# Attention scores from fp32 queries and keys on 32-row tiles, in place of bf16 thirds that pass through DRAM

**Profiler page.** One profiled execution on the slowest core, in us unless ns is written; L12 is line 12 of the kernel. 1 busy time (PEld: TensorE's weight loads), 2 busy tenths in 40 slices (PEclk: granted clock), 3 DMA queues, 4 the chain that ended last, 5 costly groups with the idle time before them and its releaser, 6 DMA issues. The chain is left out here.

```text
span 574.7 us, 5672 instructions; the slowest of 8 cores (563.9 to 574.7 us)
## 1 busy us (share of the span) xinstructions
PE 438.9 (76%) x1960; PEld 193.1 (34%) x1960; DVE 289.8 (50%) x541; ACT 214.1 (37%) x428; POOL 151.4 (26%) x166
## 2 busy tenths in 40 slices
PE   1498897933798785898897869358978877789885
PEld 1153352411333331343233424224534433234223
DVE  3435954724845673684667692431445434532340
ACT  2114313410254562664565454144322314242330
POOL 4191340400642312644542370330010010000000
PEclk9989999975877996997999895569667558797996
DMA  8920000391293166017600000000000000000001
GB/s 257 347 89 1 1 1 0 83 145 19 78 143 51 62 84 83 2 42 125 83 2 1 2 2 1 0 2 0 1 0 1 1 0 0 1 0 1 0 0 29
DMA packets 11773, 25.02 MB, mean 44 GB/s; under 512 B 3232, under 2 KB 9568, under 8 KB 11232
## 3 DMA queue, kind: packets, MB, share of 16 engines
q1 hardware_dynamic: 11504, 24.50, 20.8%
q10 hardware_dynamic: 240, 0.15, 0.1%
HBM read 19.38 MB, written 5.11 MB: 43 GB/s over the span
## 5 line engine op out<-in xcount | busy, mean ns | idle before, releaser
L1069 DVE TENSOR_REDUCE a_nmx<-a_s 128x2 f32<-128x768 f32 x96 | 89.8, 951 | 41.0 <-PE a_s L897 40.7
L1005 ACT ACTIVATE a_et<-a_st 128x384 f32<-128x384 f32 x192 | 84.3, 493 | 61.3 <-PE a_st L911 59.3
L1716 DVE TENSOR_TENSOR k_gw<-k_gl,k_w 128x768 f32<-128x768 f32 x32 | 30.5, 953 | 48.9 <-PE k_a L1472 38.5
L1661 ACT ACTIVATE k_gl<-k_l 128x768 f32<-128x768 f32 x36 | 29.1, 811 | 52.1 <-PE k_l L1578 52.1
L897 PE MATMUL a_s<-n_ke,n_qe 96*128 96x384 bf16 x96 | 27.6, 382 | 19.1 <-PEq L74 14.7
L1578 PE MATMUL k_l<-k_hTr,w 64*128 64x384 f32 x144 | 39.7, 611 | 1.6 <-ACT k_r1wTf L1616 1.6
L911 PE MATMUL a_st<-a_qe,a_ke 99*128 99x384 bf16 x96 | 28.9, 365 | 13.0 <-DMA a_qe<-a_nT 7.0
L911 PE MATMUL a_st<-n_qe,n_ke 99*128 99x384 bf16 x96 | 29.3, 366 | 5.2 <-ACT a_et L1005 4.0
L1472 PE MATMUL k_a<-k_gw,w 128*64 128x384 f32 x128 | 30.8, 566 | 0.0
L897 PE MATMUL a_s<-a_ke,a_qe 96*128 96x384 bf16 x96 | 25.5, 348 | 6.0 <-DMA a_ke<-n_scratch 3.4
L923 PE MATMUL a_av<-a_et,a_val 128*32 128x384 f32 x192 | 24.2, 585 | 0.5
(11 more groups left out here) (378 smaller groups left out, 799.9 us busy)
## 6 DMA issues: line engine op xcount, KB each, us to landing
n_scratch<-n_parts SPq DMA_DIRECT2D x16, 288.0 KB, 2.3
w<-pack_dram SPq DMA_DIRECT2D x1, 3920.0 KB, 31.3
n_qe<-n_scratch SPq DMA_DIRECT2D x12, 192.0 KB, 6.7
n_ke<-n_scratch SPq DMA_DIRECT2D x12, 192.0 KB, 11.0
a_qe<-n_scratch SPq DMA_DIRECT2D x12, 192.0 KB, 6.9
a_ke<-n_scratch SPq DMA_DIRECT2D x12, 192.0 KB, 13.4
x_r<-x_dram SPq DMA_DIRECT2D x1, 2048.0 KB, 10.9
t_x<-x_dram SPq DMA_DIRECT2D x1, 2048.0 KB, 19.6
```

The source lines that it names most:

```text
L1005: act.activation(ET[g % 2][:, 2 * a + m, j, :], st_ps[m][:, 0:L], ACT.Exp).then_inc(s["ex"], 1)
L1069: v.tensor_reduce(nmx[g % 4][:, ic, a, :], s_ps[t % 2][:, :, 0:L], AX_X, ALU.max, negate=True).then_inc(s["mx"], 1)
L1661: act.activation(gl[tile % 3][:, :, :], l_ps[at % 2][:, :, 0:L], ACT.Gelu).then_inc(s["l_used"], 1)
L1716: v.tensor_tensor(gw[e % 2][:, :, :], gl[(NE * n + e) % 3][:, :, :], w_ps[:, 0:L].unsqueeze(1).broadcast_to([128, 2, L]), ALU.mult).then_i ...
```

**Starting point.**

- time, median of 3 (lowest to highest): 577.93 us (574.23 to 578.24)
- profiled execution: its own time, span of the slowest core: 576.56 us, 574.7 us
- TensorE (PE), weight loads (PEld): 438.9 us (76%), 193.1 us (34%)
- VectorE (DVE), ScalarE (ACT), GpSimd (POOL): 289.8 us (50%), 214.1 us (37%), 151.4 us (26%)
- DMA: 25.02 MB, 11773 packets
- granted TensorE clock, mean of the core: 0.829

**Computes.**

```python
q = (x @ Wq).reshape(b, n, 2 * H, DH).transpose(0, 2, 1, 3) * DH ** -0.5   # H = 8, DH = 16, n = 384
k, v = jnp.split(x @ Wkv, 2, axis=-1)                                      # k like q; v in 8 heads of 32
attn = jax.nn.softmax(jnp.einsum('bhid,bhjd->bhij', q, k), axis=-1).reshape(b, H, 2, n, n)
out = jnp.einsum('bhij,bhjd->bhid', attn[:, :, 0] - lam * attn[:, :, 1], v)
# layer norm of each head's 32 outputs, a sigmoid gate, and x + out @ Wout
```

**Patch.** The projection weights are laid out so that one projection gives four score maps, 32 rows each (16 channels, one row for the shift, 15 zeros); 8 projections per image instead of 4. Queries and keys stay in SBUF as fp32. Row 16 of each key block is 1 and of each query block 0. The negated maxima go straight into column 16 of 32-wide blocks, a transpose puts them on that row, and VectorE adds the transposed block to the queries (`qS`), so that the shifted product subtracts them. Both score products contract over 32 rows; in one step the scores use one half of the 128 rows and the shifted scores the other (`1 - t % 2`). The scores run 8 units ahead instead of 14. All splits into parts, the DRAM scratch and the maxima's DMA are gone. The steps of the tasks are laid out anew (23 tasks per image instead of 19), and the first routing's norm is done later in the last image.

```diff
-    ("aqk", 512), ...
+    ("aqk", 1024), ...
-    front["qe"], front["ke"] = (sb(n, [KR, 16, L], BF16) for n in ("qe", "ke"))
+    front["qT"], front["kT"] = (sb(n, [128, QK, L]) for n in ("qT", "kT"))      # QK = 4
+        FRONT = [("ht", 0)] + [("qk", c) for c in range(2 * QK)] + [("vg", c) for c in range(NT)]
+        FRONT_AT = [(0,), (1,), (2, 3), (4,), (5, 6), (7,), (8, 9), (10, 11)]
-                store_parts(sp, front["parts"], front["scratch"], s["e_lo"], 0, in_dram, (0, 1, 2))
-                load_parts(sp, front["scratch"], front["qe"], front["ke"], in_dram, 0, s["e_qe"], 0, range(0, 3))
...
-                sp.wait_ge(s["e_qe"], 192)
-    AHEAD = 14
+    AHEAD = 8
-        FRAMES = [
-            {1: ("nt", 1), 4: ("vg", 1, 0), 5: ("vg", 1, 1), 6: ("vg", 1, 2), 7: ("nt", 2), 8: ("ht", 2), 9: ("ot", 0), 10: ("qk", 2, 0),
...
+        def frame(n):
+            tasks = {4: ("nt", GROUPS * n + 1), 10: ("nt", GROUPS * n + 2), 16: ("nt", GROUPS * n + 3),
+                     9: ("ot", GROUPS * n), 15: ("ot", GROUPS * n + 1), 21: ("ot", GROUPS * n + 2)}
+            if n + 1 < B:
+                tasks |= {22: ("nt", GROUPS * n + 4), 2: ("ht", n + 1), 17: ("vg", n + 1, 0), 18: ("vg", n + 1, 1), 19: ("vg", n + 1, 2)}
+                tasks |= {u: ("qk", n + 1, c) for c, u in enumerate((5, 6, 7, 8, 11, 12, 13, 14))}
...
+        PRIMING = {7: ("nt", 0)}
+        def unit_of_shifted(t):
+            return t // U, t // ROWS, (t % ROWS) // 2, 1 - t % 2
                 def scores(t):
-                    if t % U == 0 and n >= 1:
-                        pe.wait_ge(s["qe"], 192 * n)
+                    if t % ROWS == 0 and n >= 1:
+                        pe.wait_ge(s["qk"], 2 * QK * (n - 1) + 2 * c + 2)
                     if t >= 2:
                         pe.wait_ge(s["mx"], t - 1)
                     for m in range(2):
-                        mm = pe.matmul(s_ps[t % 2][:, m, 0:L], qe[n % 2][0:96, 2 * hd + m, 128 * ic:128 * ic + 128], ke[n % 2][0:96, 2 * hd + m, :],
+                        rows = slice(ROW * (2 * a + m), ROW * (2 * a + m) + ROW)
+                        mm = pe.matmul(s_ps[t % 2][:, m, 0:L], qT[n % 2][rows, c, 128 * ic:128 * ic + 128], kT[n % 2][rows, c, :],
                 def shifted_scores(t):
-                        pe.wait_ge(s["nx"], 16 * g + 16)
+                        pe.wait_ge(s["qs"], g + 1)
                     for m in range(2):
                         if t >= 1:
                             pe.wait_ge(s["ex"], 2 * t + m - 1)
-                        pe.matmul(st_ps[m][:, 0:L], ke[n % 2][:, 2 * hd + m, 128 * j:128 * j + 128], qe[n % 2][:, 2 * hd + m, :],
+                        pe.matmul(st_ps[m][:, 0:L], kT[n % 2][rows, c, 128 * j:128 * j + 128], qS[g % 2][rows, :],
                     if name == "nt":
-                        pe.wait_ge(s["nlo"], m + 1)
-                            mm = pe.matmul(misc[0:12, 128 * j:128 * j + 128], np_[m % 2][:, j].rearrange("p a b -> p (a b)"), identb[:, :],
+                        pe.wait_ge(s["mx"], ROWS * m + ROWS)
+                            mm = pe.transpose(misc[:, 128 * j:128 * j + 128], nmx[m % 2][:, j].rearrange("p a b -> p (a b)"), W("ident"))
...
# ScalarE
-                        act.mul(parts[:, c, 0, :], misc[:, 0:L], DH ** -0.5 if c < 2 else 1.0).then_inc(s["hi"], 1)
+                        act.mul((kT if c % 2 else qT)[m % 2][:, c // 2, :], misc[:, 0:L], 1.0 if c % 2 else DH ** -0.5).then_inc(s["qk"], 1)
-                        act.copy(nT[m % 2][:, :], misc[0:12, 0:L]).then_inc(s["nT"], 1)
-                        act.dma_start(qe[m // GROUPS % 2][96:KR, Q * (m % GROUPS):Q * (m % GROUPS) + Q, :], nT[m % 2][:, :]).then_inc(s["nx"], 16)
# VectorE
-                    v.tensor_reduce(nmx[g % 4][:, ic, a, :], s_ps[t % 2][:, :, 0:L], AX_X, ALU.max, negate=True).then_inc(s["mx"], 1)
+                    v.tensor_reduce(nmx[g % 2][:, ic, 2 * a:2 * a + 2, DH], s_ps[t % 2][:, :, 0:L], AX_X, ALU.max, negate=True).then_inc(s["mx"], 1)
-                        v.scalar_tensor_tensor(rest[c % 2][:, :], misc[:, 0:L], DH ** -0.5 if c < 2 else 1.0, parts[:, c, 0, :],
-                                               ALU.mult, ALU.subtract).then_inc(s["rest"], 1)
+                    if name == "nt":
+                        v.tensor_tensor(qS[m % 2][:, :], misc[:, 0:L], qT[m // GROUPS % 2][:, m % GROUPS, :], ALU.add).then_inc(s["qs"], 1)
```

More of the change, by code:

```diff
@@ L86, in _ @@
             sp.wait_ge(stored, 16)
-Q_PARTS, K_PARTS = (0, 0, 0, 1, 1, 2), (0, 1, 2, 0, 1, 0)
-KR = 96 + 3
+QK, ROW = HEADS // 2, 32
 def front_buffers(nc, ctx):
@@ L100, in front_buffers @@
     front["hn"], front["hT"] = sb("hn", [128, NT + 1, C]), sb("hT", [128, L])
-    front["zero"] = sb("zero", [128, 1])
-    front["parts"] = sb("parts", [128, 4, 3, L], BF16)
-    front["rest"] = [sb(f"rest{k}", [128, L]) for k in range(2)]
-    front["qe"], front["ke"] = (sb(n, [KR, 16, L], BF16) for n in ("qe", "ke"))
+    front["qT"], front["kT"] = (sb(n, [128, QK, L]) for n in ("qT", "kT"))
     front["val"], front["th"] = (sb(n, [128, NT, INNER]) for n in ("val", "th"))
-    front["scratch"] = nc.dram_tensor("n_scratch", (3, 2, 2, 128, L), BF16, kind="Internal").ap()
     return front
[L110 to L123, removed]
 def tok_stage(nc, mem, x, pack, txt):
@@ L172, in tok_stage @@
             ex z rz rzx p1 p2 v_ps vs b_ps b_used agg agb o_ps po o_done
-            fold_ps fold e_ones0 e_vsum e_vneg e_vcent e_vw e_pad e_one e_sm e_nm e_hc e_hs e_ssq e_ve e_rs e_hn e_ps e_ht e_hi e_rest e_mid e_lo e_val e_q_dram e_k_dram e_qe""")
-        FRONT = [("ht", 0)] + [("qk", c) for c in range(4)] + [("vg", c) for c in range(NT)]
+            fold_ps fold e_vsum e_vneg e_vcent e_vw e_pad e_one e_sm e_nm e_hc e_hs e_ssq e_ve e_rs e_hn e_ps e_used""")
+        FRONT = [("ht", 0)] + [("qk", c) for c in range(2 * QK)] + [("vg", c) for c in range(NT)]
+        FRONT_AT = [(0,), (1,), (2, 3), (4,), (5, 6), (7,), (8, 9), (10, 11)]
         front_ps = [(ahead_ps, stats_ps, misc)[j % 3] for j in range(len(FRONT))]
@@ L234, in attention_front @@
                     pl.tensor_tensor(front["rs"][:, :], front["ve"][:, :], half[:, 0:NT], ALU.pow).then_inc(s["e_rs"], 1)
[L235 to L241, removed]
                 def patch_means(m, k, i):
@@ L319, in attention_front @@
                     hT, bank = front["hT"], front_ps[j]
+                    if j >= 1:
+                        pe.wait_ge(s["e_used"], max(j - 2, 1))
                     if name == "ht":
@@ L351, in output @@
                     if n == PAIRS - 1:
-                        pe.wait_ge(s["e_val"], NT)
+                        pe.wait_ge(s["e_used"], len(FRONT))
                     pe.wait_ge(s["rp"], n + 1)
@@ L414, in body @@
                         if last:
-                            attention_front(c)
+                            for j in FRONT_AT[c]:
+                                attention_front(j)
                     if not last:
@@ L457, in attention_front @@
                     if name == "ht":
-                        act.copy(front["hT"][0:64, :], bank[0:64, 0:L]).then_inc(s["e_ht"], 1)
+                        act.copy(front["hT"][0:64, :], bank[0:64, 0:L]).then_inc(s["e_used"], 1)
                     if name == "qk":
-                        act.mul(front["parts"][:, c, 0, :], bank[:, 0:L], DH ** -0.5 if c < 2 else 1.0).then_inc(s["e_hi"], 1)
+                        act.mul(front["kT" if c % 2 else "qT"][:, c // 2, :], bank[:, 0:L], 1.0 if c % 2 else DH ** -0.5).then_inc(s["e_used"], 1)
                     if name == "vg":
                         act.copy(front["val"][:, c, :], bank[:, 0:INNER])
-                        act.activation(front["th"][:, c, :], bank[:, INNER:2 * INNER], ACT.Tanh, scale=0.5).then_inc(s["e_val"], 1)
+                        act.activation(front["th"][:, c, :], bank[:, INNER:2 * INNER], ACT.Tanh, scale=0.5).then_inc(s["e_used"], 1)
                 def prologue():
@@ L590, in centred_values @@
                     v.memset(values[64:65, :, DV - 1], 1.0).then_inc(s["e_vw"], 1)
[L592 to L597, removed]
                 def output(n, k):
@@ L659, in body @@
                             ahead(n + 1, 1 - k, c)
-                        if 1 <= c <= 4 and last:
-                            attention_rest(c - 1)
                     v.wait_ge(s["agg"], CH * n + CH + 2)
@@ L688, in attention_stage @@
         sm, nm, ve, rs, hc, hs, hn, hT = (front[n] for n in ("sm", "nm", "ve", "rs", "hc", "hs", "hn", "hT"))
-        zero, parts, rest, scratch = (front[n] for n in ("zero", "parts", "rest", "scratch"))
-        one, identb = sb("one", [128, 1]), sb("identb", [128, 128], BF16)
-        qe, ke = ([front[n], sb(n, [KR, 16, L], BF16)] for n in ("qe", "ke"))
+        one = sb("one", [128, 1])
+        qT, kT = ([front[n], sb(n, [128, QK, L])] for n in ("qT", "kT"))
+        qS = [sb(f"qS{k}", [128, L]) for k in range(2)]
```

(169 more changed lines are left out.)

41 lines of the change are left out of this document (11 added, 30 removed), and 9 rows, old and new, of the table FRAMES.

**Effect.** Slower: a run takes 1.0% more time than it did.

The new kernel takes 583.06 us (median of 11, 577.24 to 605.02) against 577.17 us (11 runs of before beside it, 571.32 to 582.73): ratio 1.0105, 95% interval 1.0069 to 1.0140, so about 1% slower. Ratios leave disturbed executions out, so they need not be the quotient of the medians. The profiled execution took 577.24 us, with a span of 575.5 us on its slowest core, core 1; its granted clock is 0.851.

A forecast was written before the change was run, and what follows sets the result against it. The prediction took TensorE as nearly the limit of attention's steady part, the rest being waits between engines. It summed 577.9 - 18 (start) - 10 (steady part) = 550 us, range 522 to 588.

The forecast's parts named there:

- The start: Start of attention: without scratch loads and with a shorter run-ahead, less a longer front, 18 us saved, all on the path.
- The scratch loads: Between the tokenizer's end and TensorE's first score product: 13.8 us of waiting for queries and keys vanish.
- The longer front: Start of attention: four more projections and copies give back about 3 us of the saving.
- The run-ahead of 8 units in place of 14: Priming before the first shifted product: of 19.4 us about 12 stay, a saving of 7 us.
- The steady part: Attention's steady units: without maxima's DMA waits and key loads, despite more projections, 10 us shorter in all.
- The waits for DMA: Steady part of attention: waiting on the maxima's DMA, 7.0 us in one group, and the loads of keys go.
- The price of the four overlapping products: Steady units: scores and shifted scores on opposite row halves mostly overlap, about 1.1 to 1.3 us of TensorE per unit.
- The strongest counter-case named: Steady units: pairs do not overlap, 2.2 instead of 1.16 us a unit, about 615 us; chance of slower overall 0.21.

**Why the prediction was wrong.**

The forecast was 550 us, faster: 18 us gained at the start of attention and 10 us in its steady part. Measured: 1% slower, ratio 1.0105. The main cause is that the fp32 products and projections fill the TensorE time that the waits left free: in the two middle images it works 98 of 100 us instead of 82 of 99. So the middle gains nothing, and at the end of attention, where the new order of steps adds two waits and the clock falls to its lower level, the full engine takes 12 us longer. Of the some 33 us between forecast and time about 9 belong to the start, 12 to the middle and 12 to the end, by the medians of the cores; the token stage, 2.4 us shorter on the median core, was in no term, and no run tested why.

**The start: mechanism right, size half.** The scratch loads were said to cost 13.8 us of waiting between the tokenizer's last write and TensorE's first score product. That row is of the slowest core, and the longest wait of the eight; the median is 10.6 us, and 1.3 after the change. The longer front was put at 3 us and costs 4.3. The run-ahead of 8 units in place of 14 was to bring the stretch from the first score product to the first shifted one from 19.4 to 12 us; its median went from 18.3 to 15.1. Those units are fp32 at a granted clock of 0.53 (126 to 141 us of the slowest core), and the maxima, transposed by 137.6 us, were added at 140.9, because VectorE did the next image's norm first, which waits for GpSimd. In all 9.0 us instead of 18.

**The steady part: the failed step is that fewer waits make shorter units.** The waits for DMA were to go and to leave the steady part 10 us shorter; the first image takes 0.6 us more and the second and third together 100.1 us instead of 98.9. The price of the four overlapping products, 1.1 to 1.3 us a unit, was about right: 0.86 us where all four start together, 1.43 where the shifted pair waits for an exponential, and 1.07 on average over the two middle images (TensorE is busy with one of them or more for 51 us, in 48 units); before, at a clock of 0.90, it was 0.94. With the offset of the rows undone alone, 47 units took 20 us longer and the kernel 640.16 us, so the overlap is real and carries the change. But the 17 us that TensorE stood idle in these two images did not come off the units, they were filled, all but 2: although the granted clock rose from 0.90 to 1.00, TensorE works about 6 us more on the score products and 11 more on the projections, of which only four of one image fell into this stretch before (3.5 us) and sixteen of two images do after (14.6 us). Of that busy time not all is paid: with eight of the sixteen products left out the stretch took 96.7 us, 0.43 us less for each, so what sets the rest of the pace is open.

**The last image: it was in no term of the sum.** It went from 49.0 to 56.6 us, and to 61.4 on the slowest core, which sets the time. Two things lengthen it. One is order: VectorE adds the last maxima only behind the first routing's top-two, and TensorE stands meanwhile. With that addition moved ahead, and the third image's output projection moved out of the end, the median last image took 50.6 us; with the shorter hand-over this gives the median core its 12 us back. The other is the clock. Before, with bf16 products, the length followed the clock little: 45.7 to 50.1 us over granted clocks of 0.77 to 0.85. After, it does: in that reordered kernel two cores of one execution did the same 333 TensorE records in 49.1 us at 1.00 and 62.3 us at 0.74, and the kernel still took 577.49 us. With five of the six 4-column routing products left out as well, every core stayed at 1.00, 48.0 us, and the kernel took 563.12 us, ratio 0.978. So the early fall of the clock comes with those products; why it stays down on some cores and comes back on others is open. On the core of the changed kernel that stayed down TensorE was busy for 3.00 of 3.00 and 3.96 of 4.00 us when it fell. The Trainium skill, in "TensorE: Matmul & The Clock Gate", section "Why this matters for your kernels", ties drops to gaps between bursts of matmuls. The trace agrees for the later fall, behind the wait for the top-two (core 4: TensorE busy for 0.00 of 2.00 us from 336 to 338, clock 0.86 from 338 to 340 and 0.50 after it); for the early one there is no such gap in the measurement.

**The hand-over, from the last shifted product to the token stage: an order that was not priced.** The third image's output projection came to stand between the last unit and the last heads' statistics; VectorE waits 7.7 us for it, and the stretch grew from 20.5 to 24.9 us. Moving it to step 20 of the last image brought 18.5 us.

The strongest counter-case named, two pairs that do not overlap, at 615 us (its terms give 610 or 620), did not occur; with the offset undone, which is that case, the kernel took 640. The true way to the other side was another: the same pace in the middle, and an end that pays for late waits and a slower clock with a busier engine.

**What to carry to other kernels.**

Removing waits of an engine is worth nothing if the change fills them with its own work: sum the engine's busy time of the stage after the change, not only the waits that go. An engine near 100% turns dips of its clock into time, so look at the granted clock in the stage's last stretch, and at what small work and late waits stand there. With eight cores the slowest counts: read all cores' spans, since six of them may show a gain that the time does not.

**What the runs showed of the hardware.**

Four fp32 products of 32 rows, 128 columns of weights and 384 moving columns, on four different row groups and into four banks, took 0.86 us together at the upper clock; with both pairs on the same two row groups the same four took 1.49 us. The Trainium skill's "TensorEngine Tiling (Array Packing)", section "Theoretical Speedup", gives up to four times for a dimension of 32; the trace agrees in kind, tiles on different rows run side by side, but no run here shows the whole factor. Without the offset a steady unit took 0.43 us longer on average. Unexpected was the clock: 1.5 us of 4-column products in an otherwise full stretch came before a fall to 1.2 GHz that lasted to the end of attention on some cores (in the reordered kernel 0.74 over the last image, 62.3 us), and dead products in the last units made the kernel 1.5% faster.
